# Attention with exact row maxima: two banks for the exponentials' scores and four for the maxima's, in place of three and three

## The chip, the cores and the metric

The kernel runs on one core of one Trainium2 chip. The metric is the device time of one execution in microseconds. The engines named below are TensorE (PE, with its weight loads as PEld), VectorE (DVE), ScalarE (ACT), GpSimd (POOL) and the DMA queues, issued here mostly by SyncE (SP).

## The reference

One transformer layer over 2048 tokens of width 128, batch 1: causal attention with 16 heads of width 8 and rotary positions, a residual and a layer norm, then a mixture of 8 experts (two chosen per token, hidden width 352), a residual and a layer norm.

```
q, k = rope(heads(x @ W_q.T + b_q)), rope(heads(x @ W_k.T + b_k))
v = heads(x @ W_v.T + b_v)
probs = softmax((q @ k.T + causal_mask) / sqrt(8))
x = layernorm(x + (probs @ v) @ W_o.T + b_o)
sel = top2(softmax(x @ gate_w.T) + expert_bias)
x = layernorm(x + sum of (silu(xe @ w1) * (xe @ w3)) @ w2 over the two experts)
```

## The kernel before, in words

The queries are cut into four tiles of 512, the heads into four groups of four. A *step* is one tile with one group: 16 steps, numbered 0 to 15. A step handles the keys in blocks of 128; one key block for the four heads of a step is a *quad*. Tile i needs the blocks up to its diagonal, so the steps of tiles 0 to 3 have 4, 8, 12 and 16 quads, 160 in all. The last four quads of a step lie on the diagonal: the first of them covers all 512 queries, the next ones 384, 256 and 128.

The softmax needs the maximum of each row of scores ahead of the exponentials. So the scores are computed twice. In the first way (`max_task`, queries on the partitions) TensorE computes 128 queries by 512 keys into one PSUM bank (L1225, with a mask at L1230 on the diagonal), and VectorE reduces the bank to one maximum per row (`reduce_max`, L943). There are 640 such tasks: 16 are done ahead of the loop (`AHEAD`), and `tasks_done` spreads the others over quads 0 to 138. Each step's maxima are finished before that step begins; they are turned into a shift that goes into the queries as extra rows. In the second way (`scores`, keys on the partitions) TensorE computes 128 keys by up to 512 queries for one head (L1295, masks at L1300), and ScalarE writes the exponentials to SBUF (L813). `weigh` multiplies the exponentials of the quad before with the values (L1323), in two halves of the queries.

Nothing schedules this but the written order. On TensorE a full quad t reads: score 0, maximum, score 1, maximum, first half of the product of quad t-1, score 2, maximum, score 3, maximum, second half, then maxima left over and other jobs (transposes of finished heads, output projection, routing; `JOBS`). In the narrow quads of the diagonal both halves of the product stand behind score 3. Each engine takes its instructions in that order, and a waiting instruction holds what is behind it.

PSUM has eight banks of 512 fp32 columns. Four form the tensor `scoresT` (`st[:, 0..3]`); the others are `bank4` (`acc`, the sums of the products), `bank5` and `bank6` (`mx0`, `mx1`), and `bank7` (`side`, for the jobs). Two pools are used in turn:

- Scores of head number m = 4t + h go to bank m % 3 of `scoresT` (`st_bank`). The score waits until the exponential that read the bank last is done (`st_used`, semaphore `exp_done`). From quad 140 on (`FREE_FROM`), with the maxima over, it is bank m % 4.
- Task k of the maxima goes to `bank5`, `bank6` or the third bank of its pool, by k % 3: `acc` for the 16 tasks ahead of the loop, the fourth bank of `scoresT` afterwards (`max_bank`). From k = 3 on it waits until task k - 3 has been reduced (`max_read`).

From about 508 us the experts follow, which use the same banks for other things and are not touched.

Of the kernel before, what the change touches and what calls it, by code (L numbers as in the profile page):

```python
# [39 lines left out]
G = 4  # L40
# [12 lines left out]
def slot(g, hh):  # L53

    return RESIDUES[g] + GROUPS * hh
# [53 lines left out]
AHEAD = FIRST_TASK[1]  # L109
# [36 lines left out]
def task(k):  # L146

    n = max(m for m in range(STEPS) if FIRST_TASK[m] <= k)
    r = k - FIRST_TASK[n]
    return n, r // BPT % G, r % BPT, r // (BPT * G)  # L150
# [22 lines left out]
FREE_FROM = MAX_QUAD[STEPS - 1] + 2  # L173


def st_bank(m):

    return m % 4 if m // G >= FREE_FROM else m % 3


def st_used(m):

    return max([p + 1 for p in range(max(0, m - 4), m) if st_bank(p) == st_bank(m)], default=0)


def side_jobs():
# [51 lines left out]
def build(nc, a, const, out):  # L238
    ctx = ExitStack()
    with ctx:  # L240
# [3 lines left out]
        def sem(name):  # L244
            return ctx.enter_context(nc.semaphore(name))
# [7 lines left out]
        st = ctx.enter_context(nc.psum_tensor("scoresT", [P, G, QT], F32))  # L253
        acc, mx0, mx1, side = bank
        maxbank = [mx0, mx1]


        def max_bank(k):
            b = k % 3
            return maxbank[b] if b < 2 else acc if k < AHEAD else st[:, 3, :]  # L260


        ident = sb("ident", [P, P])
# [126 lines left out]
        max_ready, max_read = sem("max_ready"), sem("max_read")  # L390
# [322 lines left out]
        def _(act):  # L713
# [91 lines left out]
            for t in range(QUADS + 1):  # L805
                if t < QUADS:
                    q0 = first_query(t)
                    if t >= 2:
                        act.wait_ge(pv_done, t - 1)
                    for hh in range(G):  # L810
                        m = G * t + hh
                        act.wait_ge(st_ready, m + 1)
                        nc.scalar.activation(probs[:, t % 2, hh, q0:QT], st[:, st_bank(m), q0:QT], ACT.Exp, scale=SCALE).then_inc(exp_done, 1)  # L813
                if t == QUADS:
                    copy_rows_T(0)
                if t in FIRST_QUAD[1:]:

                    n = FIRST_QUAD.index(t) - 1
                    act.wait_ge(pv_done, t)
                    if n >= 2:  # L820
                        act.wait_ge(side_ready, JOB_NO["heads", n - 2] + 1)
                    nc.scalar.activation(osb[:, n % 2, :], acc[:], ACT.Copy).then_inc(acc_read, 1)
                if t == 0:
                    round_second(2, 0)
                    round_second(2, 1)
                if t == LAST_TILE_AT + 2:
                    act.wait_ge(pool_const, 2)
                    act.dma_start(xs_dram[E * CAP:XS_ROWS, :].rearrange("(e p) w -> p e w", p=P), padrow[:, E:2 * E, :]).then_inc(spares_written, 16)
                if t == LAST_TILE_AT:
                    round_first(TILES - 1)  # L830
                if t == LAST_TILE_AT + 1:
                    round_second(TILES - 1, 0)
                    round_second(TILES - 1, 1)
                jobs(t)
# [32 lines left out]
        def _(dve):  # L867
# [71 lines left out]
            def reduce_max(k):  # L939
                n, hh, bb, c = task(k)  # L940
                w = QT if c < n // GROUPS else (bb + 1) * P
                dve.wait_ge(max_ready, k + 1)
                V.tensor_reduce(mpart[:, n % 4, c, bb * G + hh:bb * G + hh + 1], max_bank(k)[:, 0:w], X, ALU.max).then_inc(max_read, 1)  # L943
# [216 lines left out]
        def _(pe):  # L1160
# [43 lines left out]
            def max_task(k):  # L1204
                n, hh, bb, c = task(k)
                i, h = n // GROUPS, slot(n % GROUPS, hh)
                if k == FIRST_TASK[n]:
                    g = n % GROUPS

                    if i:  # L1210
                        pe.wait_ge(q_loaded[g], 16 * PARTS * PARTS * i)
                    if i == 0 and g == 0:
                        pe.wait_ge(first_half, 16 * 2 * LOADS)
                    if i == 0 and g == GROUPS // 2:
                        pe.wait_ge(second_half, 16 * 2 * LOADS)
                    if i and g == 0:
                        pe.wait_ge(k_loaded[i], 16 * LOADS)
                if k >= 3:
                    pe.wait_ge(max_read, k - 2)
                diag = c == i  # L1220
                w = (bb + 1) * P if diag else QT
                dst = max_bank(k)
                for lane in range(P // STRIP):
                    own = slice(lane * STRIP, (lane + 1) * STRIP)
                    last = M.matmul(dst[own, 0:w], QA[0:SPAN, h, bb * P + lane * STRIP:bb * P + (lane + 1) * STRIP], KA[0:SPAN, h, c * QT:c * QT + w],  # L1225
                                    start=True, stop=True, skip_group_check=True)
                if diag:
                    for lane in range(P // STRIP):
                        own = slice(lane * STRIP, (lane + 1) * STRIP)
                        last = M.matmul(dst[own, w - P + lane * STRIP:w], identb[:, own], mask_qk[:, lane * STRIP:P], start=False, stop=True, skip_group_check=True)  # L1230
                last.then_inc(max_ready, 1)
# [47 lines left out]
            def scores(t, hh):  # L1279

                n = STEP_AT[t]
                i, g = n // GROUPS, n % GROUPS
                kb = t - FIRST_QUAD[n]
                q0 = first_query(t)
                m = G * t + hh
                h, dst = slot(g, hh), st[:, st_bank(m)]
                if kb == 0 and hh == 0:
                    pe.wait_ge(q_shifted[g], 16 * (i + 1))
                if st_used(m) > 0:
                    pe.wait_ge(exp_done, st_used(m))  # L1290
                if m == G * FREE_FROM:
                    pe.wait_ge(max_read, TASKS)
                for lane in range(P // STRIP):
                    own = slice(lane * STRIP, (lane + 1) * STRIP)
                    last = M.matmul(dst[own, q0:QT], KA[0:ROWS, h, kb * P + lane * STRIP:kb * P + (lane + 1) * STRIP], QA[0:ROWS, h, q0:QT],  # L1295
                                    start=True, stop=True, skip_group_check=True)
                if kb >= i * BPT:
                    for lane in range(P // STRIP):
                        own = slice(lane * STRIP, (lane + 1) * STRIP)
                        last = M.matmul(dst[own, q0:q0 + (lane + 1) * STRIP], identb[:, own], mask_kq[:, 0:(lane + 1) * STRIP], start=False, stop=True,  # L1300
                                        skip_group_check=True)
                last.then_inc(st_ready, 1)
# [45 lines left out]
            for k in range(AHEAD):  # L1348
                max_task(k)
# [3 lines left out]
            for t in range(QUADS + 1):  # L1353

                ahead = list(range(tasks_done(t - 1), tasks_done(t))) if t < QUADS else []
                if t == 0:
                    for k in ahead:
                        max_task(k)
                    ahead = []
                if t < QUADS:  # L1360
                    for hh in range(G):
                        scores(t, hh)
                        for k in ahead[hh:hh + 1]:
                            max_task(k)
                        if hh == 1 and t and first_query(t) == 0:
                            weigh(t - 1, 0)
                if t == QUADS:
                    rows_T(0)
                if 1 <= t <= QUADS:
                    if t == QUADS or first_query(t):  # L1370
                        weigh(t - 1, 0)
                    weigh(t - 1, 1)
                for kind, n in JOBS.get(t, []):
                    if kind == "shift":
                        job(kind, n)
                for k in ahead[G:]:
                    max_task(k)
                for kind, n in JOBS.get(t, []):
                    if kind != "shift":
                        job(kind, n)  # L1380
# [80 lines left out]
```

## Time and profile before

| | |
|---|---|
| median of 3 runs | 637.09 us (633.62 to 638.41) |
| the profiled execution | 635.88 us |
| its span, first to last instruction | 634.0 us |
| TensorE busy | 555.2 us (88%) |
| VectorE busy | 482.0 us (76%) |
| ScalarE busy | 388.9 us (61%) |

Busy time is what the profile shows of instructions, not of useful work: matmuls are pipelined, and their ends are modelled. So for TensorE the starts are the better guide: the time from the start of one group of four matmuls to that of the next, in ordinary work and where something is waited for. A wait is put down to the semaphore that came last.

### The profile page before, as it was taken

What the parts mean: (1) busy time and instruction counts of PE and PEld (TensorE: products, weight loads), DVE (VectorE), ACT (ScalarE), POOL (GpSimd) and SP (SyncE); (2) the same over time, 40 slices, a digit from 0 to 9 for tenths busy, and PEclk for the clock granted to TensorE, in tenths of its full rate; (3) what the DMA queues carried; (4) which work ended last, traced back from release to release, by engine and by line L of the source; (5) the groups of instructions that cost most, each with busy time, mean ns of one, the idle gap of its engine ahead of it and who ended that gap; (6) DMA issues with size and microseconds to landing.
All of it is one profiled execution on the core that took longest, in us unless ns stands there. A gap on an engine that the chain in (4) does not pass through costs nothing. (4 is left out here: it accounts for less than half of the span.)

```text
span 634.0 us, 25423 instructions
## 1 busy us (share of the span) xinstructions
PE 555.2 (88%) x10686; PEld 384.2 (61%) x10686; DVE 482.0 (76%) x1121; ACT 388.9 (61%) x854; POOL 162.9 (26%) x251
## 2 busy tenths in 40 slices
PE   5788888999899999989999998889998989789930
PEld 2346535666457766557777466358474578789930
DVE  6878779898999999988989989989940056745525
ACT  2225336766667766767778776668789955444414
POOL 5716006000062010071000010240000024855545
PEclk9859889999999999999999999999999999999975
DMA  6532102201102101011010100010000011322142
GB/s 166 161 103 85 49 21 79 74 22 39 55 29 65 56 3 56 2 47 47 12 48 15 45 3 3 3 37 4 2 4 21 2 31 47 93 78 67 55 131 88
DMA packets 35260, 30.92 MB, mean 49 GB/s; under 512 B 4370, under 2 KB 32988, under 8 KB 35148
## 3 DMA queue, kind: packets, MB, share of 16 engines
q1 hardware_dynamic: 30336, 22.86, 12.6%
q0 software_dynamic: 2272, 4.72, 2.3%
q8 instruction: 85, 1.39, 0.9%
q10 hardware_dynamic: 2540, 1.72, 0.9%
q14 instruction: 27, 0.22, 0.1%
HBM read 12.80 MB, written 6.85 MB: 31 GB/s over the span
## 5 line engine op out<-in xcount | busy, mean ns | idle before, releaser
L813 ACT ACTIVATE probs<-scoresT 128x512 f32<-128x512 f32 (+3 forms) x640 | 306.4, 532 | 122.5 <-PE scoresT L1300 59.3
L943 DVE TENSOR_REDUCE mpart<-bank 128x1 f32<-128x512 f32 (+3 forms) x432 | 247.8, 602 | 26.1 <-PE bank L1230 12.7
L1295 PE MATMUL scoresT<-QA,KA 110*32 110x512 bf16 (+3 forms) x2560 | 248.6, 351 | 2.6 <-ACT probs L813 2.3
L1225 PE MATMUL bank<-KA,QA 107*32 107x512 bf16 (+3 forms) x1728 | 178.7, 358 | 15.7 <-DVE mpart L943 13.1
L1323 PE MATMUL bank<-probs,vaug 128*9 128x256 f32 (+2 forms) x2432 | 177.9, 357 | 3.8 <-ACT probs L813 1.5
L943 DVE TENSOR_REDUCE mpart<-scoresT 128x1 f32<-128x512 f32 (+1 forms) x208 | 125.5, 603 | 8.5 <-PE scoresT L1230 3.8
L1295 PEld LDWEIGHTS scoresT<-QA,KA 110*32 110x32 bf16 x2560 | 100.7, 97 | 41.3 <-issue 7.4
L1225 PEld LDWEIGHTS bank<-KA,QA 107*32 107x32 bf16 x1728 | 64.8, 97 | 56.1 <-DVE mpart L943 36.8
L1225 PE MATMUL scoresT<-KA,QA 107*32 107x512 bf16 (+3 forms) x832 | 89.7, 355 | 5.4 <-DVE mpart L943 5.1
L1323 PEld LDWEIGHTS bank<-probs,vaug 128*9 128x9 f32 x2432 | 71.9, 90 | 35.1 <-ACT probs L813 6.0
L609 POOL CAST msplit<-negm 128x16 bf16<-128x16 f32 x16 | 3.1, 197 | 262.6 <-DVE negm L950 262.6
L1300 PE MATMUL scoresT<-mask_kq,identb 128*32 128x32 bf16 (+3 forms) x1024 | 70.2, 202 | 0.0
L1390 PE MATMUL scoresT<-pro,probs 128*128 128x128 f32 (+1 forms) x468 | 63.3, 276 | 5.4 <-issue 3.5
L1390 PEld LDWEIGHTS scoresT<-pro,probs 128*128 128x128 f32 (+1 forms) x468 | 56.0, 182 | 6.7 <-issue 5.6
L1127 DVE COPY probs<-pro 128x352 f32 x78 | 23.6, 345 | 38.9 <-PE bank L1323 26.9
L1230 PE MATMUL bank<-mask_qk,identb 128*32 128x128 bf16 (+3 forms) x692 | 49.8, 209 | 0.3 <-issue 0.3
L695 POOL DMA_INDIRECT expert_rows<-probs,pro x39 | 39.7, 1018 | 33.1 <-ACT probs L843 30.8
L1300 PEld LDWEIGHTS scoresT<-mask_kq,identb 128*32 128x32 bf16 x1024 | 43.6, 98 | 7.2
L1225 PEld LDWEIGHTS scoresT<-KA,QA 107*32 107x32 bf16 x832 | 32.2, 97 | 24.1 <-DVE mpart L943 16.8
L1142 DVE TENSOR_TENSOR probs<-probs,scoresT 128x384 f32<-128x384 f32 x39 | 21.6, 553 | 24.2 <-ACT probs L850 18.8
L1404 PE MATMUL bank<-pro,probs 128*128 (+1 forms) x234 | 33.1, 277 | 1.5 <-DVE probs L1142 1.4
L634 POOL DMA_INDIRECT routed_rows<-routed,r_slot x32 | 31.3, 977 | 9.3 <-issue 8.1
(165 smaller groups left out, 494.1 us busy)
## 6 DMA issues: line engine op xcount, KB each, us to landing
KA<-late_use SPq DMA_DIRECT2D x27, 128.0 KB
QA<-pro SPq DMA_DIRECT2D x108, 32.0 KB
pro<-in_L_ffn_w SPq DMA_DIRECT2D x16, 176.0 KB, 2.4
pro<-routed_rows SPq DMA_DIRECT2D x39, 66.0 KB
pro<-const_cos_sin SPq DMA_DIRECT2D x8, 256.0 KB
pro<-expert_rows SPq DMA_DIRECT2D x4, 512.0 KB, 5.5
QA<-pro SPq DMA_DIRECT2D x18, 64.0 KB
xres<-in_L_attn_x SPq DMA_DIRECT2D x4, 256.0 KB, 7.9
```

The lines of the kernel that those rows point to most:

```text
L634: pool.indirect_dma_start(xs_dram, bass.IndirectOffsetOnAxis(ap=r_slot[:, i % 2, b, k:k + 1], axis=0), routed[:, r, :], None).then_inc(sca ...
L695: pool.indirect_dma_start(yt_dram, bass.IndirectOffsetOnAxis(ap=f_dst[:, j % (2 * PLACES), 0:1].bitcast(I32), axis=0), f_out[:, j % OUTS, ...
L813: nc.scalar.activation(probs[:, t % 2, hh, q0:QT], st[:, st_bank(m), q0:QT], ACT.Exp, scale=SCALE).then_inc(exp_done, 1)
L943: V.tensor_reduce(mpart[:, n % 4, c, bb * G + hh:bb * G + hh + 1], max_bank(k)[:, 0:w], X, ALU.max).then_inc(max_read, 1)
L1127: V.tensor_copy(f_w[:, j % 2, k, :], w[:, bass.ds(e, 1), :].rearrange("p e f -> p (e f)")).then_inc(f_w_copied, 1)
L1225: last = M.matmul(dst[own, 0:w], QA[0:SPAN, h, bb * P + lane * STRIP:bb * P + (lane + 1) * STRIP], KA[0:SPAN, h, c * QT:c * QT + w], start ...
L1230: last = M.matmul(dst[own, w - P + lane * STRIP:w], identb[:, own], mask_qk[:, lane * STRIP:P], start=False, stop=True, skip_group_check=True)
L1295: last = M.matmul(dst[own, q0:QT], KA[0:ROWS, h, kb * P + lane * STRIP:kb * P + (lane + 1) * STRIP], QA[0:ROWS, h, q0:QT], start=True, sto ...
L1300: last = M.matmul(dst[own, q0:q0 + (lane + 1) * STRIP], identb[:, own], mask_kq[:, 0:(lane + 1) * STRIP], start=False, stop=True, skip_gro ...
L1323: last = M.matmul(acc[hh * 32:hh * 32 + C + 1, cols], vaug[:, kb, hh * GROUPS + RESIDUES[g], :], probs[:, t % 2, hh, cols], start=kb == 0 ...
L1390: last = M.matmul(dst[0:n, c * P:(c + 1) * P], f_w[:, j % 2, k, c * P:c * P + n], f_xT[:, j % 2, :], start=True, stop=True)
L1404: last = M.matmul(f_out_bank[j % 2], f_hT[0:n, j % 2, c, :], w2[0:n, bass.ds(e, 1), c, :], start=c == 0, stop=c == FC - 1)
```

## The change

While there are maxima, the four banks of `scoresT` and the two of `bank5` and `bank6` are shared out anew. Scores alternate between banks 0 and 1 of `scoresT`, so score m waits for exponential m - 2. Maxima of the loop take four banks by k % 4: `bank5`, `bank6` and banks 2 and 3 of `scoresT`, so task k waits for the reduction of task k - 4. The 16 tasks ahead of the loop keep their three banks (`bank5`, `bank6`, `acc`), and from quad 140 on scores have four banks as before. `max_used` works out which reduction a task has to wait for, across the change from three to four banks as well.

```
 def st_bank(m):
-    return m % 4 if m // G >= FREE_FROM else m % 3
+    return m % 4 if m // G >= FREE_FROM else m % 2

+def max_bank_no(k):
+    return k % 3 if k < AHEAD else k % 4
+
+def max_used(k):
+    return max([p + 1 for p in range(max(0, k - 4), k) if max_bank_no(p) == max_bank_no(k) and (p < AHEAD) == (k < AHEAD) or
+                max_bank_no(p) == max_bank_no(k) and max_bank_no(k) < 2], default=0)
...
         def max_bank(k):
-            b = k % 3
-            return maxbank[b] if b < 2 else acc if k < AHEAD else st[:, 3, :]
+            b = max_bank_no(k)
+            return maxbank[b] if b < 2 else acc if k < AHEAD else st[:, b, :]
...
-                if k >= 3:
-                    pe.wait_ge(max_read, k - 2)
+                if max_used(k) > 0:
+                    pe.wait_ge(max_read, max_used(k))
```

No engine's instructions change places. On TensorE, in quad 133 (a full quad of step 14), this stands before; of each group of four strips the first is shown:

```order
L1295 MATMUL scoresT<-QA,KA 32x512 [waits exp_done]
L1225 MATMUL bank5<-KA,QA 32x512 [waits max_read]
L1225 MATMUL bank6<-KA,QA 32x512 [waits max_read]
L1323 MATMUL bank4<-probs,vaug 9x256 [waits exp_done]
L1225 MATMUL scoresT<-KA,QA 32x512 [waits max_read]
```

and now, at the same places:

```order
L1306 MATMUL scoresT<-QA,KA 32x512 [waits exp_done]
L1236 MATMUL scoresT<-KA,QA 32x512 [waits max_read]
L1236 MATMUL bank5<-KA,QA 32x512 [waits max_read]
L1334 MATMUL bank4<-probs,vaug 9x256 [waits exp_done]
L1236 MATMUL bank6<-KA,QA 32x512 [waits max_read]
```

A maximum that went to one bank goes to another, and two of four go to `scoresT` where one of three did; the values that the waits ask for differ, not their kinds.

## Rows read from the trace of the kernel before

**Rows 1.** The page, part 1: busy us, share of the span, instructions.

```profile
PE 555.2 (88%) x10686; PEld 384.2 (61%) x10686; DVE 482.0 (76%) x1121; ACT 388.9 (61%) x854; POOL 162.9 (26%) x251
```

**Rows 2.** Windows: stretch, length, busy us (instructions) PE PEld DVE ACT POOL, PEclk, DMA, GB/s.

```profile
41.00:112.00 71.00, 61.37 (x1430) 38.12 (x1426) 56.29 (x118) 31.73 (x77) 22.97 (x37) 0.90 0.22 65
...
300.00:400.00 100.00, 96.42 (x2080) 66.21 (x2076) 92.54 (x190) 74.03 (x152) 2.81 (x10) 1.00 0.07 20
...
470.00:510.00 40.00, 36.87 (x789) 19.66 (x781) 0.70 (x3) 38.38 (x88) 1.20 (x7) 1.00 0.04 10
```

**Rows 3.** The page, part 5: group xcount | busy us, mean ns of one | idle before.

```profile
L813 ACT ACTIVATE probs<-scoresT 128x512 f32<-128x512 f32 (+3 forms) x640 | 306.4, 532 | 122.5 <-PE scoresT L1300 59.3
L943 DVE TENSOR_REDUCE mpart<-bank 128x1 f32<-128x512 f32 (+3 forms) x432 | 247.8, 602 | 26.1 <-PE bank L1230 12.7
```

**Rows 4.** Waits from 112 to 470 us: us in total, times, longest us.

```profile
PEld bank L1225 <- DVE mpart L943: 23.0, 60, 1.6
PEld scoresT L1225 <- DVE mpart L943: 14.6, 32, 1.9
...
PEld scoresT L1295 <- ACT probs L813: 1.7, 5, 0.8
...
DVE mpart L943 <- PE bank L1230: 8.3, 22, 0.8
DVE mpart L943 <- PE bank L1225: 4.5, 10, 1.4
```

**Rows 5.** Timeline, quad 134, full width: start us, us, what [idle before].

```profile
455.62 0.39 PE L1295 MATMUL scoresT<-QA,KA 110*32 110x512 bf16 x4
455.84 0.39 PE L1225 MATMUL bank<-KA,QA 107*32 107x512 bf16 x4
...
456.12 0.60 ACT L813 ACTIVATE probs<-scoresT 128x512 f32<-128x512 f32 x1 [0.28 <-PE scoresT L1295]
...
456.93 0.39 PE L1295 MATMUL scoresT<-QA,KA 110*32 110x512 bf16 x4
```

**Rows 6.** Timeline, quad 81, second of a diagonal: first exponential, third score, two maxima's loads.

```profile
307.93 0.49 ACT L813 ACTIVATE probs<-scoresT 128x384 f32<-128x384 f32 x1 [0.49 <-PE scoresT L1300]
...
308.21 0.44 PE L1295 MATMUL scoresT<-QA,KA 110*32 110x384 bf16 x4
...
308.57 0.10 PEld L1225 LDWEIGHTS bank<-KA,QA 107*32 107x32 bf16 x4 [0.15 <-DVE mpart L943]
...
309.17 0.10 PEld L1225 LDWEIGHTS bank<-KA,QA 107*32 107x32 bf16 x4 [0.26 <-DVE mpart L943]
```

**Rows 7.** Timeline, quads 82, 83, 84: of each an exponential and the score concerned.

```profile
310.71 0.38 ACT L813 ACTIVATE probs<-scoresT 128x256 f32<-128x256 f32 x1 [0.98 <-PE scoresT L1300]
...
310.98 0.29 PE L1295 MATMUL scoresT<-QA,KA 110*32 110x256 bf16 x2
...
312.64 0.28 ACT L813 ACTIVATE probs<-scoresT 128x128 f32<-128x128 f32 x1 [0.44 <-PE scoresT L1300]
...
312.73 0.26 PE L1295 MATMUL scoresT<-QA,KA 110*32 110x128 bf16 x2
...
314.79 0.59 ACT L813 ACTIVATE probs<-scoresT 128x512 f32<-128x512 f32 x1
...
315.09 0.38 PE L1295 MATMUL scoresT<-QA,KA 110*32 110x512 bf16 x1
```

**Rows 8.** Timeline, turn from quad 84 to quad 85.

```profile
315.20 0.68 DVE L943 TENSOR_REDUCE mpart<-bank 128x1 f32<-128x512 f32 x1
...
315.34 0.60 ACT L813 ACTIVATE probs<-scoresT 128x512 f32<-128x512 f32 x1
...
315.56 0.38 PE L1295 MATMUL scoresT<-QA,KA 110*32 110x512 bf16 x1
...
315.93 0.10 PEld L1225 LDWEIGHTS bank<-KA,QA 107*32 107x32 bf16 x4 [0.26 <-DVE mpart L943]
...
316.53 0.10 PEld L1225 LDWEIGHTS bank<-KA,QA 107*32 107x32 bf16 x4 [0.42 <-DVE mpart L943]
```

## The prediction

> **What bounds the kernel now.** I read the busy shares first [rows 1]: TensorE 88%, VectorE 76%, ScalarE 61% of the span. The average hides stages, so the windows come next [rows 2]. From 300 to 400 us TensorE is busy 96.42 us and VectorE 92.54 us of 100, at a granted clock of 1.00: two engines near their limit, where each delay of one can become idle time of the other. From 470 us on there are no maxima left, VectorE does 0.70 us of 40, ScalarE 38.38: exponentials bound that stage, and the change leaves its banks as they are. From 41 to 112 us the clock is 0.90 on average and loads and rotations lie between. So the change is decided in the 358 us from 112 to 470, which hold steps 4 to 14, eleven of the sixteen.
>
> The waits of that stretch [rows 4] say which pool of banks is short now. Weight loads of maxima wait for a reduction of VectorE in 60 + 32 cases, 23.0 + 14.6 = 37.6 us. Loads of scores wait for exponentials 1.7 us, 5 times. The load row idles in ordinary work too: groups start 0.22 apart (455.62, 455.84 [rows 5]) and a load takes 0.10, so 0.12 of each wait is no loss; 37.6 - 92 x 0.12 = 26.6 us is what TensorE loses to maxima, 2.4 us per step. In the other direction VectorE waits for TensorE's maxima 8.3 + 4.5 us [rows 4], 1.2 us per step. Only that can be won for good: where VectorE is never idle, a TensorE that runs further ahead merely waits later.
>
> **What the change removes and adds.** The order of the instructions stays; only banks and waits differ. The reductions and exponentials keep their sizes (a reduction 0.602 us, an exponential 0.532 us on average [rows 3]).
>
> *A fourth bank for maxima.* Task k waits for the reading of k - 4, not k - 3, one reduction earlier. In each step VectorE falls behind once, where it has the heads, norms and routing to do besides, and is short of work once, where the quads are narrow. A deeper queue moves one reduction from the first place to the second: at most 0.60 us per step, the reduction's own time [rows 3].
>
> *Two banks for scores.* Score m waits for the exponential m - 2. What that costs is read from where score m starts now and where exponential m - 2 ends, plus 0.05 us from a release to the start behind it (a reduction ends at 315.20 + 0.68 = 315.88, the maximum that waits for it starts loading at 315.93 [rows 8]).
>
> In a full quad nothing is lost: the first exponential ends at 456.12 + 0.60 = 456.72, the third score starts at 456.93 [rows 5], 0.21 later, 0.16 more than needed. The product of half a quad that stands between second and third score makes that room.
>
> On the diagonal it doesn't stand there, the scores are narrow, and masks lengthen the way to the exponential. Quad 81, 384 wide: exponential one ends at 307.93 + 0.49 = 308.42, score three starts at 308.21 [rows 6]: it would wait 0.26. Quad 82, 256 wide: 310.71 + 0.38 against 310.98, wait 0.16. Quad 83, 128 wide: 312.64 + 0.28 against 312.73, wait 0.24. Quad 84, the next step's first, whose fourth score needs the second exponential: 314.79 + 0.59 against 315.09, wait 0.34 [rows 7]. These add up, since each quad's first exponential starts after idle time of ScalarE (0.98 before 310.71 [rows 7]) and so moves with the scores: 1.00 us. In quad 85 the first score needs the exponential that ends at 315.34 + 0.60 = 315.94 and starts at 315.56 now [rows 8]: 0.43, of which 0.34 has been waited already, 0.09 more, since ScalarE runs without a pause there and doesn't move. In all 1.09 us per step. Behind a waiting score stand, on TensorE's one queue, the maxima and products; VectorE waits for those maxima.
>
> *Both together, in one step.* The five quads now hold four waits for maxima: in quad 81 the loads at 308.57 and 309.17 [rows 6], in quad 85 those at 315.93 and 316.53 [rows 8]. By the starts (308.21 to 308.57 is 0.36, 315.56 to 315.93 is 0.37, against 0.22) each costs about 0.15. The fourth bank or the later arrival takes them away: quad 81 0.26 - 0.30 = -0.04, quads 82 to 84 +0.74, quad 85 0.09 - 0.30 = -0.21, together +0.49. I credit 0.1 for the rest of the step, where more waits for maxima lie but VectorE is mostly the bound, and take +0.4 per step: 11 x 0.4 = +4.4, rounded to +4 for the first steps' small gain, where TensorE waits for much else.
>
> The bounds: the whole score wait and no gain in all fourteen steps that have such a diagonal ahead of 470 us, 14 x 1.09 = +15; the whole gain and no loss, 14 x 0.60 = -8.
>
> The Trainium skill, Perfetto Trace Analysis, section Identifying Performance Opportunities, says that the same gap repeating on an engine that should be saturated can mean too little PSUM for the next tile. By that rule alone the repeated wait for maxima calls for the fourth bank, and the sum would be -8. Where the trace differs is the price of the bank it is taken from: the 1.00 us of waits that it opens on the diagonal [rows 6, 7].
>
> **The number.** The profiled execution took 635.88 us in all, 1.2 below the median of the runs, 637.09. 635.88 + 4 is 640; against the median 641.
>
> **The rivals.**
> *Scores decide (slower).* The waits of two banks hold 1.0 us per step and the fourth bank returns nothing, because VectorE was not short of work where TensorE gets further ahead. It decides from where a step's score waits exceed the waits for maxima that they replace by more than 0.45 us (6.4 / 14). For it: the 1.09 above leaves out quads in which ScalarE is late from a copy. Against it: VectorE's 12.8 us of waiting [rows 4] shows that it is short at times. 14 x 1.0 = 14: 651 us. Chance 0.23.
>
> *The fourth bank decides (faster).* A TensorE that arrives later on the diagonal still finds VectorE with queued work, so the score waits cost nothing, and 0.45 to 0.60 per step is won: 14 x 0.5 = 7: 630 us. For it: 26.6 us of TensorE's loss. Against it: the 1.00 us of score waits [rows 6, 7] lies in one run of quads, against 0.60 of waits for maxima around it that could absorb them. Chance 0.11.
>
> *Nothing moves.* Waits change their name and the later wait of quad 85's kind absorbs all: 637 +- 2. Chance 0.18.
>
> *The clock falls.* More short pauses on TensorE could cost it the high clock. In the trace the granted clock is 1.00 from 300 to 400 us [rows 2] with the 37.6 us of waits around it [rows 4], and a wait of 0.3 is no longer than those. At 1.2 GHz one full quad of 2.6 us (1.3 from 455.62 to 456.93 is half of it [rows 5]) would take twice that; one per step is 14 x 2.6 = 36: 673 us. Chance 0.02. The Trainium skill, TensorE: Matmul & The Clock Gate, section on psum-queue depth-cycling, tells of a kernel whose micro-idles between matmul groups made the clock swing; the trace's 1.00 speaks against that here.
>
> The forecast, +1 to +7, keeps 0.46.
>
> **Range and chances.** The forecast's own range is 638 to 644. The range of eight in ten takes in no change, most of the slower rival and the edge of the faster: 631 to 651. About 1% (6.4 us) is what a measurement can tell. Faster by over 1%: most of the faster rival, 0.09. Slower by over 1%, above 643.5: the slower rival, the clock, and the forecast's upper edge, 0.29. Within: 0.62.
>
> **What would show each step.** In the profile of the changed kernel: (1) loads of maxima waiting for reductions fall from 37.6 us to below 25 between 112 and 470; (2) loads and matmuls of scores waiting for exponentials rise from 1.7 us to over 10, most in narrow quads and the first two of a step; (3) the third score of a full quad waits for nothing; (4) VectorE's waits for maxima stay near their sum, as gains and delays meet; (5) the stage from the last maximum on keeps its length; (6) the clock stays 1.00. Wrong would be the forecast if (2) stayed under 5 us, since then the diagonal has more room than the rows show, or if the waits for maxima did not fall, since then the queue's depth was not what held TensorE.

## The result, and the profile after

The changed kernel takes 630.24 us (median of 20 runs, 625.95 to 635.36) against 634.09 us for the kernel before on the same chip (20 runs, 630.25 to 638.41). The ratio is 0.9941, 95% interval 0.9924 to 0.9959: 3.85 us faster. The forecast was 641.0, 4 us slower, with a range of 631 to 651. The profiled execution took 630.26 us, its span is 628.4. Here and below, ratios leave out the slow executions, those over 1.5% above the fastest of their kernel, and medians hold all.

Most of the signs that the prediction named came as it said. The sum over them did not. Lines have moved by 11: L1225 is L1236 now, L1295 is L1306, L813 is L824, L943 is L954.

The busy shares, the page's part 1, answer to [rows 1]; TensorE's busy time is the same:

```profile
PE 555.7 (88%) x10686; PEld 353.4 (56%) x10686; DVE 481.9 (77%) x1121; ACT 392.3 (62%) x854; POOL 162.7 (26%) x251
```

The exponentials keep their length, 0.532 us [rows 3] (page, part 5: group, count, busy us, mean ns, idle before):

```profile
L824 ACT ACTIVATE probs<-scoresT 128x512 f32<-128x512 f32 (+3 forms) x640 | 310.2, 532 | 114.3 <-PE scoresT L1311 53.3
```

The waits from 112 to 470 us (us in total, times, longest) answer to [rows 4]:

```profile
PEld scoresT L1306 <- ACT probs L824: 47.6, 182, 0.6
PEld scoresT L1236 <- DVE mpart L954: 10.5, 23, 1.4
PEld bank L1236 <- DVE mpart L954: 8.2, 20, 1.0
DVE mpart L954 <- PE scoresT L1241: 7.0, 17, 0.7
...
DVE mpart L954 <- PE scoresT L1236: 4.3, 8, 1.4
...
DVE mpart L954 <- PE bank L1236: 2.9, 9, 1.0
...
DVE mpart L954 <- PE bank L1241: 1.9, 5, 0.8
```

Loads that wait for maxima went from 37.6 us to 18.7. Loads of scores that wait for exponentials went from 1.7 us, 5 times, to 47.6 us, 182 times. VectorE waits 16.1 us for maxima (the last four kinds above), before 8.3 + 4.5 [rows 4] and another 3.1 for `scoresT`. Read by the sums alone, 46 us of new waits replace 19 us of old ones, and the kernel ought to be slower. Quad 134 shows why that is no price; its timeline (start, length, what, idle before) answers to [rows 5]:

```profile
449.82 0.41 PE L1306 MATMUL scoresT<-QA,KA 110*32 110x512 bf16 x4
...
451.00 0.10 PEld L1306 LDWEIGHTS scoresT<-QA,KA 110*32 110x32 bf16 x4 [0.18 <-ACT probs L824]
451.13 0.41 PE L1306 MATMUL scoresT<-QA,KA 110*32 110x512 bf16 x4
```

The third score's load waits 0.18 us for an exponential, and yet its matmul starts 1.31 us after the first score's (451.13 - 449.82), as before (456.93 - 455.62 [rows 5]). The load was early, so its wait is free. On the diagonal such waits cost something; the experiments give their price. In quad 84 the fourth score's load waits 0.37, where 0.34 was forecast from [rows 7], and in quad 85 the first score's load 0.49 [rows 8] (timeline):

```profile
309.20 0.10 PEld L1306 LDWEIGHTS scoresT<-QA,KA 110*32 110x32 bf16 x4 [0.37 <-ACT probs L824]
...
309.81 0.10 PEld L1306 LDWEIGHTS scoresT<-QA,KA 110*32 110x32 bf16 x4 [0.49 <-ACT probs L824]
```

So I went by starts instead: from a quad's first score to the next quad's. Against the kernel before, the changed one is 2.21 us ahead at quad 0, 4.79 at quad 16, 5.43 at quad 144, 5.6 at the end. Three places make that up.

**The start, to quad 16: 4.79.** The granted clock is where the two differ. These are windows of the kernel before, then of the changed one (stretch, length, busy us of PE PEld DVE ACT POOL, clock, DMA share, GB/s):

```profile
14.00:48.00 34.00, 24.77 (x297) 13.08 (x301) 26.43 (x48) 9.74 (x20) 16.16 (x15) 0.71 0.44 133
68.00:92.00 24.00, 19.52 (x342) 10.03 (x342) 17.75 (x33) 7.69 (x18) 0.83 (x4) 0.86 0.07 21
```

```profile
14.00:48.00 34.00, 22.64 (x345) 12.54 (x348) 28.82 (x52) 12.47 (x26) 17.52 (x17) 0.85 0.46 140
68.00:92.00 24.00, 20.93 (x428) 11.03 (x432) 19.71 (x38) 9.11 (x22) 0.00 (x0) 0.93 0.05 15
164.00:170.00 6.00, 5.26 (x72) 2.59 (x76) 3.68 (x11) 2.56 (x5) 0.00 (x0) 0.72 0.15 44
```

The clock alternates between 2.4 GHz (1.00) and 1.2 GHz. From 14 to 48 us it averages 0.71 before and 0.85 after.

**Quad 73, the second of step 10: 2.94.** It takes 6.63 us before and 3.69 after. Its sister quad 41 takes 3.82 before. The trace of before has this stall; the prediction takes no account of it.

**The rest of quads 16 to 143: changed kernel 2.3 slower.** Of that, 1.67 is quad 34, where the changed kernel's clock falls (0.72 on average in the last row above), after TensorE has idled 1.92 us for VectorE; in the kernel before it idles 1.32 there and the clock stays up (timelines, changed kernel first):

```profile
164.74 0.18 PE L1282 MATMUL bank<-r_mask,tri 128*128 128x32 bf16 x1 [1.92 <-DVE attn L989]
```

```profile
169.73 0.18 PE L1271 MATMUL bank<-r_mask,tri 128*128 128x32 bf16 x1 [1.32 <-DVE attn L978]
```

From quad 144 on both need 157 us (156.94 before, 156.75 after).

### The profile page after: what moved, and what is told of

Read it like the earlier page. It is cut to its first block and busy times, and to the rows that moved or that the text cites. A ratio compares the mean times of both kernels' runs of the same rounds, so it can differ in the third digit from the quotient of the medians.

```text
span 628.4 us, 25423 instructions
## 1 busy us (share of the span) xinstructions
PE 555.7 (88%) x10686; PEld 353.4 (56%) x10686; DVE 481.9 (77%) x1121; ACT 392.3 (62%) x854; POOL 162.7 (26%) x251
## 5 line engine op out<-in xcount | busy, mean ns | idle before, releaser
L824 ACT ACTIVATE probs<-scoresT 128x512 f32<-128x512 f32 (+3 forms) x640 | 310.2, 532 | 114.3 <-PE scoresT L1311 53.3
L1306 PE MATMUL scoresT<-QA,KA 110*32 110x512 bf16 (+3 forms) x2560 | 236.2, 352 | 5.8 <-ACT probs L824 4.6
L954 DVE TENSOR_REDUCE mpart<-scoresT 128x1 f32<-128x512 f32 (+1 forms) x312 | 196.8, 660 | 17.6 <-PE scoresT L1241 9.7
L954 DVE TENSOR_REDUCE mpart<-bank 128x1 f32<-128x512 f32 (+2 forms) x328 | 171.4, 553 | 14.7 <-PE bank L1236 6.6
L1236 PE MATMUL scoresT<-KA,QA 107*32 107x512 bf16 (+1 forms) x1248 | 128.0, 374 | 4.1 <-DVE mpart L954 4.1
L1236 PE MATMUL bank<-KA,QA 107*32 107x512 bf16 (+3 forms) x1312 | 122.3, 338 | 9.0 <-DMA KA<-late_use 3.5
L1306 PEld LDWEIGHTS scoresT<-QA,KA 110*32 110x32 bf16 x2560 | 76.6, 95 | 89.4 <-ACT probs L824 58.0
L1334 PEld LDWEIGHTS bank<-probs,vaug 128*9 128x9 f32 x2432 | 66.8, 91 | 37.6 <-ACT probs L824 6.5
L1236 PEld LDWEIGHTS bank<-KA,QA 107*32 107x32 bf16 x1312 | 44.2, 99 | 30.6 <-DVE mpart L954 13.4
L1236 PEld LDWEIGHTS scoresT<-KA,QA 107*32 107x32 bf16 x1248 | 40.7, 97 | 21.0 <-DVE mpart L954 12.9
L1311 PEld LDWEIGHTS scoresT<-mask_kq,identb 128*32 128x32 bf16 x1024 | 36.1, 97 | 5.4
L1241 PE MATMUL bank<-mask_qk,identb 128*32 128x32 bf16 (+3 forms) x544 | 35.4, 209 | 0.0
```

The costliest lines, as they stand in the source:

```text
L1334: last = M.matmul(acc[hh * 32:hh * 32 + C + 1, cols], vaug[:, kb, hh * GROUPS + RESIDUES[g], :], probs[:, t % 2, hh, cols], start=kb == 0 ...
```

## The experiments

All but e11 change the banks, or the time at which one or both of two streams of transfers go out. Where banks change, one function says it: `pools(t)` gives for quad t the banks of scores, then those of maxima (0 to 3 are `scoresT`, 4 and 5 `bank5` and `bank6`); each group takes the bank of its pool that was used longest ago and waits for its last reader. The kernel before is `(0, 1, 2), (4, 5, 3)`, the changed one `(0, 1), (4, 5, 2, 3)`.

Each set of runs has its own runs of the kernel before, whose median differs from set to set; the ratios are to those. The last four columns are worked out from the starts of the scores in the profiled execution: start of quad 16, time from there to quad 144, quads 41 and 73.

| kernel | median us | ratio to before [95%] | to q16 | q16-144 | q41 | q73 |
|---|---|---|---|---|---|---|
| before | 634.1; 638.1, 634.1, 638.0, 633.0, 640.2 in later sets | | 112.28 | 364.80 | 3.82 | 6.63 |
| changed | 630.24 | 0.9941 [0.9924, 0.9959] | 107.48 | 364.16 | 3.69 | 3.69 |
| e1 | 630.94 | 0.9925 [0.989, 0.996] | 108.40 | 362.33 | 3.70 | 3.69 |
| e2 | 637.87 | 0.9971 [0.9906, 1.0035] | 107.32 | 370.73 | 8.39 | 6.42 |
| e3 | 638.13 | 1.0048 [1.001, 1.0087] | 112.73 | 367.68 | 3.71 | 3.69 |
| e4 | 639.18 | 0.997 [0.9905, 1.0036] | 110.83 | 361.93 | 3.69 | 3.69 |
| e5 | 640.49 | 1.0097 [1.0061, 1.0133] | 111.22 | 370.63 | 3.75 | 7.45 |
| e6 | 629.83 | 0.9927 [0.9902, 0.9952] | 108.07 | 363.22 | 3.82 | 3.80 |
| e7 | 631.36 | 0.996 [0.994, 0.998] | 108.90 | 361.95 | 3.81 | 4.02 |
| e8 | 631.17 | 0.9962 [0.9939, 0.9985] | 111.60 | 361.86 | 3.81 | 4.00 |
| e9 | 629.16 | 0.9878 [0.9831, 0.9926] | 107.49 | 363.67 | 3.69 | 3.69 |
| e10 | 630.78 | 0.9898 [0.9858, 0.9937] | 108.79 | 361.87 | 3.82 | 4.00 |
| e11 | 631.68 | 0.9905 [0.9867, 0.9942] | 107.68 | 364.20 | 3.69 | 3.69 |
| e12 | 631.03 | 0.9917 [0.9882, 0.9953] | 106.59 | 362.35 | 3.69 | 3.69 |
| e13 | 632.11 | 0.9968 [0.9942, 0.9994] | 108.84 | 364.04 | 5.88 | 4.01 |
| e14 | 634.01 | 0.9998 [0.9978, 1.0019] | 109.09 | 367.50 | 6.68 | 3.69 |
| e15 | 639.43 | 1.0056 [1.0022, 1.0089] | 109.02 | 371.85 | 6.31 | 5.98 |
| e16 | 632.63 | 0.9967 [0.994, 0.9994] | 111.57 | 365.53 | 4.78 | 6.45 |
| e17 | 630.47 | 0.9849 [0.9817, 0.9882] | 107.72 | 363.54 | 3.69 | 3.69 |
| e18 | 631.70 | 0.9872 [0.9838, 0.9905] | 112.16 | 361.80 | 3.82 | 4.00 |

### Where the gain lies: e1 to e4

```
e1: (0, 1, 2), (4, 5, 3)  for t < 16,  then (0, 1), (4, 5, 2, 3)
e2: (0, 1), (4, 5, 2, 3)  for t < 16,  then (0, 1, 2), (4, 5, 3)
e3: (0, 1), (4, 5, 3)     throughout (bank 2 unused by the loop)
e4: (0, 1), (4, 5, 2, 3), but (0, 1, 2), (4, 5, 3) in the narrow quads, from t = 16
```

> Three banks each up to quad 15 (steps 0 to 3), two for scores and four for maxima from quad 16 on (steps 4 to 14). Early theory: the change wins its time ahead of 112 us, and from there on the waits of the two score banks cost about what the fourth bank for maxima gives, so this kernel is 0 to 2.5 us slower than the one before (+0.0 to +0.4%). Late theory: the fourth bank is worth more than was credited in steps 4 to 14, so this kernel keeps most of the gain: 2.5 to 4 us faster than before.

> The mirror image: two and four banks up to quad 15, three and three afterwards. Early theory: the whole gain and more, since the cost on the later diagonals is left out: 4 to 6.5 us faster than before. Late theory: 0 to 1.5 us faster than before.

> Two banks for scores as in the change, but three for maxima as before: the cost of the lost score bank by itself, and against the changed kernel the worth of the fourth bank. Theory of the prediction's price: the score waits read from the rows (1.0 us a step) come without anything to absorb them, so this kernel is 8 to 14 us slower than before. Rival: the waits are mostly absorbed where TensorE would wait for VectorE anyway: 0 to 4 us slower than before, and the fourth bank's worth then is only 4 to 8 us.

> The changed kernel, with three banks each in the narrow quads (384, 256 and 128 queries) of steps 4 to 14, where the prediction saw the score waits. If those waits are what the second bank costs, 0.5 to 0.7 us a step come back: 5 to 8 us faster than the changed kernel, 9 to 12 faster than before. Rival: TensorE's delay on the narrow quads is absorbed by the maxima queued for VectorE, and giving back the fourth bank there costs as much: within 2 us of the changed kernel.

e1 keeps the whole gain; e2 shows none of it in its median (637.87 against 638.1, with a wide interval). So the gain in the median is tied to what runs from quad 16 on, although e2 reaches quad 16 as early as the changed kernel. Yet quad by quad the banks return almost nothing there (361.8 to 362.0 us for three and three where no quad stalls; 362.3 for e1). What e2 has are stalls: quads 40 and 41 cost 6.2 us more than in the changed kernel, quad 73 2.7. e3, with the fourth bank left out, is the slowest from quad 16 to 144 of the kernels without a stall: 367.68. Against three and three, two score banks alone cost 5.8 us there, and the fourth bank for maxima earns back 5.4 of it (e1). e4's diagonal gets shorter as meant, but nine of its twelve runs lie between 637 and 643; its profiled execution, 631.36 us, has no stall to explain them. So neither of its two expectations came for the median. Of e3's two, the price of 8 to 14 us by the prediction's rows missed, and its rival came.

### What stalls: e5 to e8

A closer look at the stall in the kernel before, on ScalarE, VectorE and TensorE (timeline; step 10 begins at 279.15):

```profile
281.85 0.60 ACT L813 ACTIVATE probs<-scoresT 128x512 f32<-128x512 f32 x1 [0.86 <-PE scoresT L1295]
281.90 0.69 DVE L943 TENSOR_REDUCE mpart<-bank 128x1 f32<-128x512 f32 x1 [0.43 <-PE scoresT L1230]
...
282.50 0.40 PE L1295 MATMUL scoresT<-QA,KA 110*32 110x512 bf16 x4 [0.65 <-ACT probs L813]
...
283.15 0.60 ACT L813 ACTIVATE probs<-scoresT 128x512 f32<-128x512 f32 x1 [0.70 <-PE scoresT L1295]
...
285.78 0.29 DVE L943 TENSOR_REDUCE mpart<-scoresT 128x1 f32<-128x128 f32 x1 [1.88 <-remote]
```

(`remote` stands where the profile finds no instruction that ended the wait.) One exponential at a time, with pauses of 0.4 to 0.9 us in which TensorE, ScalarE and VectorE all wait, and at last 1.88 us on VectorE. In the changed kernel four exponentials follow one another at the same place (its step 10 begins at 275.34):

```profile
275.89 2.19 ACT L824 ACTIVATE probs<-scoresT 128x512 f32<-128x512 f32 x4 [0.44 <-PE scoresT L1306]
```

Beside the stall run two streams of transfers: SyncE issues the nine loads of the next queries (L444), GpSimd sends eight batches of routed rows (L634). They meet only at quads 40 and 72. In the kernel before:

```profile
278.84 0.95 POOL L634 DMA_INDIRECT routed_rows<-routed,r_slot  x1 [0.30 <-issue]
...
279.18 5.87 SPq L444 DMA_DIRECT2D QA<-pro  x9
...
280.10 0.96 POOL L634 DMA_INDIRECT routed_rows<-routed,r_slot  x1 [0.30 <-issue]
```

e5 and e6 test whether three score banks at a step's start make the stall, e7 and e8 whether the streams do.

```
e5: (0, 1, 2), (4, 5, 3),  but (0, 1), (4, 5, 2, 3) in a step's first two quads, from t = 16
e6: (0, 1), (4, 5, 2, 3),  but (0, 1, 2), (4, 5, 3) in a step's first two quads, from t = 16
e7, banks as before; the nine loads, from step 4 on:
-   if t == FIRST_QUAD[n + 1] - 1 and n + GROUPS < STEPS:
...
-       sp.wait_ge(st_ready, G * FIRST_QUAD[n + 1])
+       later = 4 if m >= 4 else 0
+       if t == FIRST_QUAD[m + 1] - 1 + later:
...
+           sp.wait_ge(st_ready, G * (FIRST_QUAD[m + 1] + later))
e8, banks as before; the routed rows:
-   (22, "scale")
+   (28, "scale")
```

> Three and three banks everywhere, but two for scores and four for maxima in the first two quads of each step from quad 16 on. Theory A (what the change gains is a stall at the start of a step, which only three score banks have): quad 73 falls from 6.6 to about 3.7 us, quads 40 and 41 stay near 2.3 and 3.7, and the median comes out 5 to 8 us under the kernel before of the same call, near 631. Rival B (the gain is spread over the full quads by the fourth bank for maxima): the median stays within 2 us of the kernel before. Rival C (the stall comes and goes for reasons that have nothing to do with banks): some executions near 638 and some near 631, as before.

> The mirror of the last: two and four banks everywhere, but three and three in the first two quads of each step from quad 16 on. A: back to the time of the kernel before, median 636 to 639, with quad 73 or quads 40 and 41 long in the trace (over 5 us). B: it keeps the gain of the change, near 631. C: executions at both levels.

> The banks of the kernel before (three and three). The nine loads of the next queries that SyncE issues at the end of each step go out four quads later, from step 4 on. Theory A1 (the stall is the meeting of these loads, the routed rows and the weights of an expert with three score banks at a step's start): quads 40, 41 and 73 at 2.2, 3.8 and 3.7 us, median about 631. Rival A2 (the loads do not matter; the turn of the sums' bank does it): quad 73 stays at 6.6 us and the median within 2 us of the kernel before. A third case: the stall moves along with the loads to the fifth quads, at no gain.

> The banks of the kernel before. GpSimd sends the routed rows of a tile six quads later (28 instead of 22 quads after the tile's last step), so that they no longer lie beside a step's start at quads 40 and 72. A1: quad 73 at about 3.7 us, no long quads 40 and 41, median 631 to 633. If the loads alone make the stall: no change, median within 2 us of the kernel before, quad 73 at 6.6 us. A2: no change.

My theory that three score banks at a step's start stall fell twice over: e5 has two there and the longest quad 73 of all, e6 has three and doesn't. But e7 and e8, with the banks of the kernel before, lose the stall, each by moving one of the two streams. Windows of 8 us from the start of step 10, of before, e5, e7 and e8 in turn (the first busy number is TensorE's, the fourth ScalarE's):

```profile
279.10:287.10 8.00, 5.83 (x126) 3.83 (x115) 4.93 (x10) 4.64 (x11) 5.48 (x6) 1.00 0.41 115
```

```profile
280.80:288.80 8.00, 5.51 (x99) 2.51 (x96) 4.72 (x9) 4.60 (x9) 5.31 (x6) 0.85 0.40 117
```

```profile
275.80:283.80 8.00, 7.86 (x184) 5.34 (x175) 6.88 (x16) 6.30 (x13) 5.43 (x6) 1.00 0.18 60
```

```profile
278.50:286.50 8.00, 7.85 (x184) 5.33 (x177) 6.89 (x16) 6.29 (x13) 0.00 (x0) 1.00 0.24 67
```

With either stream alone TensorE is busy 7.86 and 7.85 us of 8, with both 5.83. Up to 1.8 us after the start of step 10, e7 and the kernel before agree to 0.03 us on TensorE, ScalarE and VectorE; then the third exponential comes at 1.79 in e7 and at 2.70 in the kernel before, and from there on all hand-overs from engine to engine are late. No engine waits for either stream by a semaphore in that stretch. Two other kinds of transfer don't account for it. In e7 the weights of an expert, which stand behind the nine loads on SyncE's queue (from 285.15 in the kernel before), go out ahead of step 10; but the stall of the kernel before has begun when they start. And a transfer of instructions begins 3.3 us after the start of step 10 and takes 1.4 us both in the kernel before and in e7. The Trainium skill, DMA: Bandwidth & Descriptors, section Issuing engines are not separate DMA queues, says that transfers started on different engines run on the same DMA engines and interleave; that the stall needs both streams agrees with it (6.63 us with both, 4.02 and 4.00 with one).

### The two bank splits without the stall: e9 to e12, e17, e18

```
e9, e17:   (0, 1), (4, 5, 2, 3), with the moves of e7 and e8
e10, e18:  (0, 1, 2), (4, 5, 3), with the moves of e7 and e8
e11:       the changed kernel, unaltered
e12:       (0, 1), (4, 5, 2, 3), with (23, "scale")
```

> The changed kernel's banks (two and four), with the query loads four quads later from step 4 on and the routed rows six quads later, so that neither lies at the start of a step with the other. Theory D (the stall at the start of step 10 or 7 needs the loads and the rows together; the banks only shift the engines against them; apart from the stall the two bank splits are worth the same): within 1.5 us of the same with three and three (next run), both near 630. Rival E (the fourth bank for maxima is worth its own 3 to 4 us): 3 us or more under the next run, near 627.

> The same two moves with the banks of the kernel before (three and three). D: near 630, no quad of steps 4 to 14 over 5 us, no execution over 636. E: 3 us or more over the run before this one.

> The changed kernel itself once more, as the measure for this call. D: 630 to 631, equal within 1.5 us to the two runs above, since its trace had no stall. E: near 630, and over the first of these runs by nothing, as the moves are worth nothing where there are four banks for maxima.

> The changed kernel's banks, with the routed rows only one quad later (23 instead of 22), which lays nearly all eight sends beside the nine query loads at quads 40 and 72. D: the stall can come with two score banks too: quad 41, 73 or a neighbour over 5 us or some executions 5 us longer than the others, median 632 to 638. If two score banks keep the stall away: 630 to 631, no quad long.

> Two and four banks with query loads and routed rows both moved away from the start of steps 7 and 10, once more. If the banks themselves are worth nothing in steps 4 to 14 (the quads of the two traces differ by 0.1 us from quad 16 to quad 128 without the stretch at half clock): within 1 us of the next run, both 629 to 631.5. If they are worth the 1.6 us that the first pair showed: 1 us or more under it.

> The same with three and three banks. If the banks are worth nothing: within 1 us of the run before, 629 to 631.5, and no execution over 636.

With both streams out of the way the kernel before's banks give 630.78 and 631.70, the changed banks 629.16 and 630.47: 1.6 and 1.2 us apart, about theory D's 1.5 and far from E's 3. The intervals of each pair overlap. The difference isn't earned from quad 16 on: there three and three takes 361.8 to 361.9 us, two and four 363.5 to 363.7, of which quad 34's fall of the clock is 1.6 to 1.7. The difference lies ahead of quad 16 (112.16 against 107.72 in e18 and e17). e12 tested nothing: GpSimd's queue held the rows where they were (first send 2.72 us ahead of step 10, 2.74 in the changed kernel), so it is the changed kernel a third time. It shows that quad 34's clock differs between executions; TensorE's idle time ahead of it is the same 1.92 us, and the clock stays up:

```profile
164.00:170.00 6.00, 6.00 (x119) 3.72 (x119) 5.42 (x15) 4.84 (x9) 0.00 (x0) 1.00 0.03 6
```

Chance is not all of it. Quad 34 takes 4.5 to 4.6 us in seven of the ten traces that have four banks for maxima in quads 32 and 33, and 2.9 in the ten that have three there. So a price of 1.6 us in part of the executions goes with the new banks.

e9 and e17 are the quickest versions in their sets, 1.2% and 1.5% under the kernel before; against the unaltered change (e11, 631.68 in e9's set) the intervals overlap.

### Why the changed kernel doesn't stall: e13 to e16

In the changed kernel the first load starts 0.10 us ahead of the third send, in the kernel before (lines above) 0.33 us behind it (quad 72):

```profile
275.16 0.64 SPq L455 DMA_DIRECT2D QA<-pro  x1
275.26 0.95 POOL L645 DMA_INDIRECT routed_rows<-routed,r_slot  x1 [0.30 <-issue]
```

Counted from the start of quad 64, the sends come 0.34 us later in the changed kernel, as VectorE's routing that they wait for (`r_slot`) ends that much later, and the loads 0.09 earlier. So it isn't longer narrow quads that move them apart, as e13's expectation has it. With two score banks and three for maxima (e3) the loads come 0.17 later and the sends not at all.

```
e13, banks as before, and e15 (twice, banks as changed), ahead of a tile's sends:
+   nc.gpsimd.tensor_scalar(delay[:, i, r, :], xres[:, i * BPT, 0:64], r_gate[:, 0, 0:1], None, ALU.mult)
e14, banks as changed, and e16, banks as before, ahead of the nine loads:
+   sp.dma_start(spare[0:1, n, :], a["L0_attn_b_q"][0:8].unsqueeze(0)).then_inc(spared, 16)
```

> The banks of the kernel before (three and three). GpSimd does one more scaling of 128 by 64 elements, into a tile of its own, ahead of a tile's sends, so that they come about 0.4 us later. Theory P (the stall depends on when the loads start against the sends: the trace of before has the first load 0.33 us after the start of the third send at quad 72 and stalls, that of the changed kernel 0.10 before it and doesn't; what the two score banks did was to let the narrow quads end later and so to move the one against the other): first load about 0.1 before the third send, quad 73 at about 3.9 us, median near 631. Rival Q (three score banks in the full quads stall whenever loads and sends meet, whatever their distance): quad 73 stays over 6 us, median within 2 us of the kernel before.

> The banks of the changed kernel (two and four), with one more small load on SyncE's queue ahead of the nine query loads, so that these come 0.4 to 0.7 us later. P: the first query load comes 0.3 to 0.5 after the start of the third send, as in the kernel before, and the stall comes too: quad 73 or 41 over 5 us in the trace or executions 5 us and more over the others, median 635 to 638. Q: no stall, near 631.

> The banks of the changed kernel, with two more scalings of 128 by 64 ahead of the sends, 0.8 us. P, if the distance counts within the 1.27 us from one send to the next: 0.3 to 0.4 after the second send's start, so the stall comes, median 635 to 638, quad 73 over 5 us. Q: no stall, near 631.

> The banks of the kernel before, with the small load of the run before last ahead of the query loads. P: first query load 0.7 to 1.0 after the third send, away from 0.33: quad 73 near 4 us, median near 631. Q: quad 73 over 6 us, median within 2 us of the kernel before.

e14 and e15 show that two and four banks give no shelter: moving loads by 0.3 us or rows by 0.8 brings the stall to the changed kernel, and in e15 both stalls, with 11 of 12 runs at 637 to 643. The median of e14, 634.0, stays under the 635 to 638 expected. Windows from quad 40 in e14, and from quads 40 and 72 in e15:

```profile
184.60:192.60 8.00, 6.12 (x124) 2.48 (x120) 4.32 (x10) 4.34 (x9) 5.61 (x6) 1.00 0.42 104
```

```profile
184.50:192.50 8.00, 5.15 (x104) 2.35 (x99) 3.99 (x10) 3.61 (x8) 6.10 (x7) 0.86 0.41 111
281.60:289.60 8.00, 5.26 (x108) 2.32 (x101) 5.01 (x9) 4.68 (x10) 6.17 (x7) 1.00 0.42 117
```

e13 loses the stall at quad 73, as expected, and gets one at quad 41, where its first load comes 0.16 behind the third send. e16 missed: the small load took only 0.30 us, not the 0.4 to 0.7 I had reckoned, and quad 73 stays at 6.45. So the timing of the two streams brings the stall or takes it away with either split of the banks; but one distance as a rule it is not. The first load 0.4 behind the third send stalls quad 41 in e2 and not in the kernel before or in e4. The Trainium skill, Trainium Architecture — The Big Picture, section What this means for kernel authors, says that engines and DMA reach SBUF by separate sides that cannot contend; by that the late hand-overs would not come from TensorE reading the queries more slowly, and no run here shows which resource it is.

## Why the prediction was wrong

Between 641.0 and 630.24 lie 10.8 us. Of these 3.0 are the base: the three runs behind 637.09 were slower than the twenty, 634.09. The rest is the sum. It had +4; the pair of traces changed by -5.6 (the medians by -3.85): -4.8 ahead of quad 16, where the sum had -0.4, -2.9 in quad 73, where it had nothing, and +2.3 in the rest of quads 16 to 143, where it had +4.4.

**The waits on the diagonal: right to 0.12 us a quad, at the step whose rows were read.** From e10 to e9, both without the stall, quads 81 to 85 change by -0.09, +0.24, +0.18, +0.30, -0.33 us; forecast were -0.04, +0.16, +0.24, +0.34, -0.21. The sum is +0.30, not +0.49. At the ends of steps 4 to 14 the same five quads change by -0.40 to +0.93, together +3.6.

**"I credit 0.1 for the rest of the step": the term that was mis-sized.** From e10 to e9, quads 16 to 144 change by +1.80 us, and by +0.13 without quad 34's clock, where 4.4 was forecast. The diagonals cost 3.6, so the rest gives back 3.5, 0.32 a step instead of 0.1. Most of it lies where VectorE has norms, routing or tables to do: -0.8 in quads 54 and 55, -1.0 in 102 to 104, -1.4 in 114 to 120. The kernel before at quad 54, VectorE and then the wait of TensorE:

```profile
226.45 0.69 DVE L943 TENSOR_REDUCE mpart<-scoresT 128x1 f32<-128x512 f32 x1
227.17 0.21 DVE L950 TENSOR_REDUCE negm<-mpart 128x16 f32<-128x48 f32 x1
227.30 0.87 DVE L957 BATCH_NORM_STATS2 stats<-late_use 128x6 f32<-128x128 f32 x4
228.20 0.38 DVE L960 BATCH_NORM_AGGREGATE mv<-stats 128x2 f32<-128x6 f32 x4
228.61 0.17 DVE L962 TENSOR_SCALAR var_eps<-mv 128x4 f32<-128x4 f32 x1
228.69 1.28 DVE L943 TENSOR_REDUCE mpart<-bank 128x1 f32<-128x512 f32 x2
...
229.43 0.40 PE L1225 MATMUL bank<-KA,QA 107*32 107x512 bf16 x4 [1.08 <-DVE mpart L943]
```

Between 227.17 and 228.69 VectorE reduces no maximum, and with three banks TensorE stands for 1.08: the quad takes 4.01 us, with four banks 2.61. I had bounded a deeper queue's worth by one reduction a step, 0.60; where VectorE is away for 1.5 us it is worth more.

**"Rounded to +4 for the first steps' small gain": missed.** The changed kernel gained 4.8 us by quad 16, with the higher clock shown above. Of it 0.96 lies ahead of task 16, the loop's first maximum, where the banks agree and can't have earned it. Ahead of the loop's first score stand eleven maxima, tasks 16 to 26, which use the new banks already. The start of task 16 and of that score, before and then after (timelines):

```profile
40.24 0.29 PE L1225 MATMUL bank<-KA,QA 107*32 107x128 bf16 x3
...
45.32 0.66 PE L1295 MATMUL scoresT<-QA,KA 110*32 110x512 bf16 x4
```

```profile
39.28 0.29 PE L1236 MATMUL bank<-KA,QA 107*32 107x128 bf16 x3
...
43.11 0.40 PE L1306 MATMUL scoresT<-QA,KA 110*32 110x512 bf16 x4
```

They take 5.08 us before and 3.83 after; 4.92 to 5.15 in the ten traces with three banks for maxima there, 3.83 to 4.19 in the ten with four. So the fourth bank earns about 1 us at this place, which the sum put at a small gain and rounded away. The other 2.6 us come between there and quad 16. In the traces of the table but e3's the start of quad 16 lies at 106.6 to 110.8 us with two and four banks in the first steps (ten traces, seven of them under 108.2) and at 108.4 to 112.3 with three and three (nine, five of them over 111). Why the clock is higher in the first set is open; chance between executions is part of it, as e1 and e18 with the same early banks differ by 3.8 us.

**The stall: not in the sum at all.** [Rows 4] comes from the trace that holds quad 73's 6.63 us beside 3.82 in quad 41. I took the sum against that execution as if its stalls would stay. The change moved the query loads against the sends by 0.43 us, most of it through VectorE's routing, and the stall went; that it went this way and not the other is luck. This is the largest single item of steps 4 to 14, 2.94 us. In the sets of e9 and e17, where the kernel before lies at 638.0 and 640.2, the same banks without the stall (e10, e18) take 7.2 and 8.5 us less; what stalls those executions held was not traced.

**The signs.** (1) and (2) came, 18.7 us and 47.6. (3) failed by the letter, since the third score's load waits 0.18, but its start is unmoved. (4) and (5) came: 16.1 us of VectorE's waits, and 157 us from quad 144 on. (6) holds from 300 to 400 us, not at quad 34, so the rival of the falling clock came at one place, for 1.67 us. The signs were all of waits, and a wait's length turned out to say little of its price. The rule of the Trainium skill, Perfetto Trace Analysis, section Identifying Performance Opportunities, that a repeating gap can mean too little PSUM, gave -8; the fourth bank's own worth is what separates e3 from e1, 367.7 against 362.3 us, 5.4 us.

**The rivals.** "The fourth bank decides", 630 us with chance 0.11, names the time that came, and not the cause: without the stall the two splits differ by +0.1 us from quad 16 on (+1.8 with quad 34's clock), and the 1 us ahead of the first score lies on no diagonal. "Nothing moves" describes the banks best from quad 16 on.

## What to carry to other kernels

Price a change of buffers by starts, unit against unit (quad 134 before and after), and not by its waits: here the change added 46 us of waits for scores, and what two score banks cost by themselves was 5.8 us (e3), of which the fourth bank returned 5.4. Ahead of a forecast, look in the trace for one unit that takes far longer than its sisters (quad 73, 6.63 against 3.82), find what only it has beside it, and treat it as a rival: a change that moves anything by a few tenths of a microsecond may take it away or bring it. And keep two streams of small transfers from starting together at a place where three engines hand work to each other; moving either one (e7, e8) was worth 2.7 and 2.9 us by itself.

## What the runs showed of the hardware

- Two streams of transfers that no engine waits for, nine loads of 32 KB and eight indirect sends, can make hand-overs from TensorE to ScalarE and VectorE late for some 5 us; the longest wait of VectorE was 2.69 us (e15). Either stream alone did not: DMA share 0.18 or 0.24 without the stall, 0.41 with it, and also 0.41 in the changed kernel without it:

```profile
275.30:283.30 8.00, 8.00 (x179) 4.24 (x171) 7.12 (x16) 6.22 (x13) 5.70 (x6) 1.00 0.41 116
```

- The same idle time of TensorE, 1.92 us ahead of quad 34, was followed by a clock of 0.72 in the changed kernel and of 1.00 in e12 (from 164 to 170 us).
- A small load ahead of others took SyncE 0.30 us to issue; each of the nine loads takes 0.65 (5.87 / 9).
